# Self attention scores by 32-row products in two row groups, two heads issued as a pair

## The chip, the cores and the metric

One core of a Trainium2 chip runs the whole kernel. The metric is the device time of one execution in microseconds, the median of the runs: 1143.13 us (three runs, 1143.12 to 1143.51).

## What is computed

A decoder layer over x (8 batches of 256 rows of 128) with a context (8 x 512 x 128): causal self attention with 16 heads of 8, cross attention with 16 heads of 64, a mixture of 8 experts and a shared one, each followed by a residual sum and a layer norm. The change touches self attention alone:

```python
q, k, v = (split_heads(x @ w.T) for w in (wq, wk, wv))      # 16 heads of 8
scores = jnp.einsum('bhtc,bhkc->bhtk', q, k) * head_size ** -0.5
scores = jnp.where(causal, scores, -jnp.inf)
attn = jax.nn.softmax(scores, axis=-1)
out = jnp.einsum('bhtk,bhkc->bhtc', attn, v)
x = _layernorm(x + out.transpose(0, 2, 1, 3).reshape(B, S, d_k) @ wo.T)
```

## The kernel before

Self attention (`self_attention`, L309 to L703) goes over 8 batches; a batch has 16 heads in 4 groups (HG = 4 heads each, so i // 4 is the group of head i). Each engine works through its own list of steps in order. The lists are made by `Order` (L46): a kind of step has a count and a first due time in units of a head, the rest follow at equal distances; the list is sorted by due time modulo the 16 units of a batch, so steps of one batch stand among those of the next. The orders are at L395 (PE), L399 (DVE), L403 (ACT) and L406 (POOL). Waits are on semaphores, and an engine that waits does nothing that stands behind.

The steps of one batch:

- **T**: PE transposes the rows of x (L629), ACT copies them rounded to fp32r (xt_hi, L491), DVE makes the rest (xt_lo, step XLO, L557).
- **K, Q**, one per group: PE makes the projection as three products (L637 to L639), ACT copies a rounded version (round_kq, L496), DVE makes k_parts or q_parts of it (L562, L568). The weights are laid out so that a group's 128 rows hold four parts r of the four heads' 8 columns (part, then head, then column); `part` (L531 to L534) subtracts the rounded value in some of the parts, so that one product over the parts has nearly fp32 precision.
- **Q_HEAD**, one per head: POOL multiplies q_parts with a mask of the head's rows (head_of, L537) and writes q_head, 128 rows of which 32 aren't zero (L458).
- **S**, one per head: PE multiplies q_head with k_parts over 128 rows, two products of 256 columns, one for each half of the queries (L653). DVE masks the result and finds its extreme (`masked`, `low`, L578) in two instructions of 128 and 256 columns.
- **EXP**: ACT, two exponentials with a read of the accumulator each (L506). **PT**: PE transposes the three blocks of probabilities (L659); ACT copies those of even heads (L513), DVE those of odd heads (L585).
- **PV**, one per group: PE, 16 products in four column groups (L677). **RECIP** (DVE, L594), **WIDE** (POOL, L473), **R** (PE transposes, L685; ACT copies, L518) bring the reciprocal sums to the layout of PV's result, **NORM** (DVE, L601) multiplies. **OUT**: PE, 16 products with the output weights (L692), and DVE adds them to x (L605). **V**: PE, six products (L645 to L647), DVE copies (L553).
- **SPLIT**: POOL prepares the weights of cross attention (L465, L467).

All of PE's results but PV's go to six banks of PSUM in turn. `Turns` (L87) numbers the steps of these kinds in PE's order; the step with number n writes to bank (n + 4) % 6, and before it PE waits until the result of step n - 6 has been read (L619 to L623, `taken` at L381): S by DVE's masking, K, Q and V by DVE, R and even PT by ACT, odd PT and OUT by DVE.

PE's order for one batch in the steady state, a prime for the next batch and a comma between units: S0' PT11 Q1', S1' K1' PT12, S2' PV2 PT13 R2, V' S3' PT14, S4' PT15 Q2', S5' K2' PT0', S6' PV3 PT1' R3, S7' PT2', S8' PT3' Q3' OUT, S9' K3' PT4', S10' PV0' PT5' R0', S11' PT6' T'', S12' PT7' Q0'', S13' K0'' PT8', S14' PV1' PT9' R1', S15' PT10'.
DVE's order is, from OUT on: OUT, Q3, S9, K3, S10, PT5, RECIP, NORM0, S11, XLO, S12, PT7, Q0, S13, K0, S14, PT9, RECIP, NORM1, S15, S0, PT11, Q1, S1, K1, S2, PT13, RECIP, V, NORM2, S3, S4, PT15, Q2, S5, K2, S6, PT1, RECIP, NORM3, S7, S8, PT3.
ACT's order is, from Q3 on: Q3, EXP7, K3, PT4, EXP8, R0, EXP9, T, PT6, EXP10, Q0, EXP11, K0, PT8, EXP12, R1, EXP13, PT10, EXP14, Q1, EXP15, K1, PT12, EXP0, R2, EXP1, PT14, EXP2, Q2, EXP3, K2, PT0, EXP4, R3, EXP5, PT2, EXP6.

Of the kernel before, what the change touches and what calls it, by code (L numbers as in the profile page):

```python
# [25 lines left out]
ALU = mybir.AluOpType  # L26
# [19 lines left out]
class Order:  # L46
# [6 lines left out]
    def __init__(self, batches, units, starts, beyond=(), only=(), without=()):  # L53
        self.batches, self.beyond, self.only, self.without = batches, beyond, only, without
        due = []
        for kind, (count, first, *step) in starts.items():
            for i in range(count):
                at = first + i * (step[0] if step else units / count)
                due.append((at % units, kind, int(-(at // units)), i))
        due.sort(key=lambda d: d[0])  # L60
        self.times = [d[0] for d in due]
        self.steps = [d[1:] for d in due]
        assert all(-1 <= rel <= 1 for _, rel, _ in self.steps)
# [245 lines left out]
def self_attention(nc, sem, sb, ps, m, mem):  # L309
# [26 lines left out]
    head_of = sb(mem, "head_of", [P, HG])  # L336
# [6 lines left out]
    q_head = sb(mem, "q_head", [P, 4, S], F32R)  # L343
# [24 lines left out]
    q_head_ready = sem("a_q_head_ready")  # L368
# [12 lines left out]
    def taken(kind, batch, i):  # L381
# [14 lines left out]
        "S": (SH, -0.5), "PT": (SH, 4.75), "K": (SG, -3.5), "Q": (SG, -4), "V": (1, 2),  # L396
# [10 lines left out]
        "Q_HEAD": (SH, 1.25), "WIDE": (SG, 10.75), "SPLIT": (3, 5.5, 5)})  # L407
# [32 lines left out]
    def gpsimd(pool, between=None):  # L440
# [12 lines left out]
        def emit(kind, b, par, i):  # L453
            if kind == "Q_HEAD":
                g = i // HG
                pool.wait_ge(q_ready, b * SG + g + 1)
                wait(pool, full["S"], b * SH + i - 3)
                pool.tensor_tensor(q_head[:, i % 4, :], q_parts[:, g % 2, :].bitcast(F32),  # L458
                                   head_of[:, i % HG:i % HG + 1].broadcast_to([P, S]),
                                   ALU.mult).then_inc(q_head_ready, 1)  # L460
# [60 lines left out]
    def vector(dve, between=None):  # L521
# [9 lines left out]
        link(dve.memset(part[:, :], 0.0))  # L531
        for rows, col in ((slice(32, 64), 0), (slice(96, 128), 0), (slice(64, 96), 1), (slice(96, 128), 1)):
            last = dve.memset(part[rows, col:col + 1], -1.0)
        link(last)  # L534
        dve.wait_ge(consts, 5)

        link(dve.tensor_reduce(head_of[:, :], ident[:, :].rearrange("p (q j c) -> p j q c", q=4, j=HG),  # L537
                               AX.XY, ALU.add))
# [10 lines left out]
        def emit(kind, b, par, i):  # L549
# [15 lines left out]
            if kind == "Q":  # L565
                dve.wait_ge(qh_done, b * SG + i + 1)
                wait(dve, q_head_ready, b * SH + HG * (i - 1))
                dve.scalar_tensor_tensor(out=q_parts[:, i % 2, :], in0=round_kq[:, 1, :].bitcast(F32),  # L568
                                         scalar=part[:, 1:2], in1=bank(banks.place("Q", b, i), S),
                                         op0=ALU.mult, op1=ALU.add).then_inc(q_ready, 1)  # L570
# [39 lines left out]
    def tensor(pe, cross, between=None):  # L610
        pe.wait_ge(consts, 4)
        pe.wait_ge(loaded_w, 64)
        for i in range(2):
            for r in range(4):
                nc.tensor.transpose(ps[:, i, :].rearrange("p (g r c) -> p g r c", g=SG, r=4)[:, :, r, :],
                                    raw[:, i, :], ident[:, :])
        nc.tensor.transpose(bank(2, P), raw[:, 2, :], ident[:, :]).then_inc(wt_full, 1)
        def emit(kind, b, par, i):
# [30 lines left out]
            if kind == "S":  # L649
                pe.wait_ge(k_ready, b * SG + i // HG + 1)  # L650
                pe.wait_ge(q_head_ready, b * SH + i + 1)
                for j in range(T):
                    last = nc.tensor.matmul(bank(s, S, j * S), q_head[:, i % 4, j * P:(j + 1) * P],  # L653
                                            k_parts[:, i // HG, :], start=True, stop=True)
                last.then_inc(full["S"], 1)
# [948 lines left out]
```

## Time and profile before

| | |
|---|---|
| median of three runs | 1143.13 us |
| span of the profiled execution | 1141.7 us, so 1.43 us of the median lie around it |
| self attention | about 10 to 190 us of the span, then cross attention and the experts |
| PE, ACT, DVE, POOL busy in the whole | 96%, 64%, 77%, 47% |
| one batch of self attention | 21.23 us: ACT 20.87, PE 20.25, DVE 19.48, POOL 13.88 busy |

The rows below are of five kinds. The windows give the busy time of each engine in a stretch. The timeline gives instructions in order of time, neighbours of one kind merged into one row with their count; start and length are in us, and what stands in brackets is the idle time before and who ended it. Lengths of neighbours overlap, since an engine begins an instruction before the one ahead of it is through; what an instruction costs its engine is the distance from its start to the next start. A first product after transposes is stamped some 0.08 us early, so S or K behind transposes is best read over both. The last kind are a line's entry in the page's groups and the list of who waited for a line.

### The profile page before, as it was taken

The numbers are of one execution on the slowest core, as the hardware profiler recorded it, in microseconds if no ns is written. First come the engines' busy times: TensorE is split into PE (matmuls) and PEld (weight loads), VectorE is DVE, ScalarE is ACT, GpSimd is POOL, SyncE is SP. The second block draws the span as 40 slices with busy tenths as digits, with TensorE's granted clock in tenths as the row PEclk, the third lists the DMA queues.
The fourth block names the chain that finished last, engine by engine and source line by source line (L and its number), as shares of the span: only waits on it lengthen the run. The fifth ranks groups of instructions, "written<-read, shape, count | busy, mean of one in ns | idle before, by whom it ended". The sixth has DMA issues, their size and how long they took to land.

```text
span 1141.7 us, 27503 instructions
## 1 busy us (share of the span) xinstructions
PE 1099.8 (96%) x8781; PEld 946.0 (83%) x8781; DVE 881.5 (77%) x2789; ACT 735.3 (64%) x1755; POOL 538.2 (47%) x881
## 2 busy tenths in 40 slices
PE   6999988999999999999999999999999999999997
PEld 6888876788887887887888888788888887999997
DVE  7999998877787777777877878877878776655555
ACT  6999997767666766766665775665767565322221
POOL 4666774544564365446456445544644432410101
PEclk9999999999999999999999999999999999999999
DMA  2000011000000000000000000000000003000000
GB/s 93 7 7 11 7 44 37 3 11 1 1 1 11 1 1 11 1 1 11 2 1 1 11 2 1 1 1 2 1 2 1 2 1 91 8 10 6 6 11 11
DMA packets 14684, 12.39 MB, mean 11 GB/s; under 512 B 1360, under 2 KB 13648, under 8 KB 14416
## 3 DMA queue, kind: packets, MB, share of 16 engines
q1 hardware_dynamic: 14128, 10.43, 3.1%
q8 instruction: 75, 1.23, 0.5%
q14 instruction: 65, 0.53, 0.2%
q10 hardware_dynamic: 416, 0.20, 0.1%
HBM read 9.57 MB, written 1.05 MB: 9 GB/s over the span
## 4 chain that ended last, share of the span: by engine, by line
PE 63%; POOL 7%; issue 4%; ACT 1%; DVE 1%; POOLq 0%; DVEq 0%; ACTq 0%
PE ps L1163 12%; PE ps L1152 12%; PE ps L1146 11%; PE ps L1568 5%; POOL xk_parts L890 3%; PE ps L1549 3%; PE ps L1550 3%; PE ps L1551 3%; PE ps L1178 3%; PE ps L1136 2%; PE ps L1137 2%; PE ps L1138 2%; PE ps L1171 2%; PE ps L1118 2%; PE ps L1120 1%
## 5 line engine op out<-in xcount | busy, mean ns | idle before, releaser
L890 POOL TENSOR_TENSOR xk_parts<-k_raw,xk_parts 64x768 fp32r<-64x768 f32 x128 | 236.0, 1844 | 313.2 <-DVE xk_parts L1009 310.5
L1033 DVE CUSTOM_DVE_ANT_0 xmasked<-ps,bar 128x768 f32<-128x768 f32 x256 | 244.2, 954 | 4.3 <-issue 0.6
L946 ACT ACTIVATE xprobs<-xmasked,xlow 128x768 f32<-128x768 f32 x256 | 238.2, 931 | 1.3 <-DVE xlow L1033 1.0
L1146 PE MATMUL ps<-xk_parts,xq_parts 128*128 128x512 f32 (+1 forms) x1024 | 232.7, 349 | 2.8 <-ACT k_raw L926 1.5
L1152 PE MATMUL ps<-ident,xprobs 128*128 128x128 f32 x1536 | 215.1, 276 | 5.6 <-DVE xlow L1033 5.4
L1146 PEld LDWEIGHTS ps<-xk_parts,xq_parts 128*128 128x128 f32 x1024 | 173.7, 189 | 29.0 <-ACT k_raw L926 3.2
L1152 PEld LDWEIGHTS ps<-ident,xprobs 128*128 128x128 f32 x1536 | 168.8, 140 | 15.3 <-DVE xlow L1033 10.2
L1163 PE MATMUL ps<-xprobs_t,xvals 128*64 128x256 f32 x1536 | 179.9, 383 | 1.1 <-issue 1.1
L1163 PEld LDWEIGHTS ps<-xprobs_t,xvals 128*64 128x64 f32 x1536 | 104.8, 137 | 57.9 <-issue 11.9
L1038 DVE COPY xprobs_t<-ps 128x768 f32<-128x768 f32 x128 | 121.6, 950 | 2.0 <-PE ps L1152 2.0
L926 ACT ACTIVATE k_raw<-ps 128x768 f32<-128x768 f32 x64 | 52.0, 812 | 102.5 <-PE ps L1120 89.6
L1364 ACT ACTIVATE xvals<-ps 128x512 f32<-128x512 f32 x71 | 42.3, 598 | 114.0 <-PE ps L1551 112.8
L506 ACT ACTIVATE probs<-masked,low 128x128 f32<-128x128 f32 (+1 forms) x256 | 115.4, 464 | 0.0
L113 DVE MEMSET xspare<- 128x1 f32 x256 | 15.1, 59 | 128.5 <-issue 109.5
L952 ACT ACTIVATE xprobs_t<-ps 128x768 f32<-128x768 f32 x128 | 103.2, 806 | 1.5
L1476 DVE TENSOR_TENSOR xvals<-ps,xvals 128x512 f32<-128x512 f32 x71 | 49.0, 692 | 68.0 <-ACT xvals L1364 68.0
L958 ACT ACTIVATE xrsum_t<-ps 128x256 f32<-128x256 f32 x64 | 24.6, 385 | 112.5 <-PE ps L1171 112.5
L458 POOL TENSOR_TENSOR q_head<-q_parts,head_of 128x256 fp32r<-128x256 f32 x128 | 76.7, 616 | 37.5 <-DVE q_parts L568 37.5
L578 DVE CUSTOM_DVE_ANT_0 masked<-ps,causal 128x128 f32<-128x128 f32 (+1 forms) x256 | 79.3, 352 | 0.0
L938 ACT ACTIVATE xvals<-ps 128x768 f32<-128x768 f32 x64 | 52.0, 812 | 40.9 <-PE ps L1138 40.9
L1568 PE MATMUL ps<-w_down,xvals 128*128 128x128 f32 x568 | 74.7, 275 | 0.5 <-DVE xvals L1476 0.5
L1009 DVE CAST xk_parts<-k_raw 64x768 fp32r<-64x768 f32 x128 | 70.2, 548 | 1.2 <-ACT k_raw L926 1.2
(246 smaller groups left out, 2531.4 us busy)
## 6 DMA issues: line engine op xcount, KB each, us to landing
ctx_in<-in_ctx SPq DMA_DIRECT2D x8, 256.0 KB, 3.4
w_rest<-in_L_ffn_w SPq DMA_DIRECT2D x2, 768.0 KB, 5.7
raw_kv<-in_L_xattn_Wkv SPq DMA_DIRECT2D x1, 1024.0 KB, 5.3
out<-state SPq DMA_DIRECT2D x8, 128.0 KB, 1.8
x_in<-in_x SPq DMA_DIRECT2D x7, 128.0 KB, 2.1
raw_q<-in_L_xattn_Wq SPq DMA_DIRECT2D x1, 512.0 KB, 6.1
wout<-in_L_xattn_Wout SPq DMA_DIRECT2D x1, 512.0 KB, 3.9
keep_all<-in_mask_BxS_bk SPq DMA_DIRECT2D x1, 512.0 KB, 5.1
```

The costliest lines, as they stand in the source:

```text
L458: pool.tensor_tensor(q_head[:, i % 4, :], q_parts[:, g % 2, :].bitcast(F32), head_of[:, i % HG:i % HG + 1].broadcast_to([P, S]), ALU.mult) ...
L506: nc.scalar.activation(probs[:, i % 4, lo:hi], masked[:, r, lo:hi], ACT.Exp, scale=-1.0, bias=low[:, r, j:j + 1], accum_out=sums[:, g % 2, ...
L578: dve.tensor_tensor_reduce(masked[:, r, lo:hi], bank(s, hi - lo, j * S), causal[:, S - (hi - lo):S], 1.0, 3e38, ALU.add, ALU.min, low[:, r ...
L890: pool.tensor_tensor(k_parts[dst, i // 2 % 2, h, :], k_raw[src, :], k_parts[src, i // 2 % 2, h, :].bitcast(F32), ALU.subtract).then_inc(k_ ...
L946: nc.scalar.activation(probs[:, i % 4, :], masked[:, i % 4, :], ACT.Exp, scale=-1.0, bias=low[:, i % 4:i % 4 + 1], accum_out=sums[:, pair ...
L952: nc.scalar.activation(probs_t[:, i % 4, :, 0, :], slot(slots.place("PT", b, 2 * i), KEYS).rearrange("p (k t) -> p k t", k=KT), ACT.Copy). ...
L1033: dve.tensor_tensor_reduce(masked[:, i % 4, :], slot(slots.place("S", b, i), KEYS), bar[:, par, :], 1.0, 3e38, ALU.add, ALU.min, low[:, i ...
L1038: dve.tensor_copy(probs_t[:, i % 4, :, 1, :], slot(slots.place("PT", b, 2 * i + 1), KEYS).rearrange("p (k t) -> p k t", k=KT)).then_inc(pt ...
L1146: last = nc.tensor.matmul(slot(s, hi - lo, lo), q_parts[:, pair % 2, h, part, t * P:(t + 1) * P], k_parts[:, pair % 2, h, lo:hi], start=pa ...
L1152: last = nc.tensor.transpose(slot(s, P, j * P), probs[:, i % 4, j * P:(j + 1) * P], ident[:, :])
L1163: last = nc.tensor.matmul(ps[h * XD:(h + 1) * XD, O_BANK + i % 2, 0:S], vals[:, i // 2 % 2, j, c:c + XD], probs_t[:, (2 * i + h) % 4, j, : ...
L1568: last = nc.tensor.matmul(slot(s, D, j * D), hidden[:, i % 3, k * S + j * P:k * S + (j + 1) * P], w_down[:, i, k, :], start=(k == 0), stop ...
```

## The change

Scores are now taken over the head's own 32 rows of q_parts and k_parts, without q_head:

- The rows of a group are laid out by head, then part, then column, so that head h of a group has rows 32 h to 32 h + 31. For that the transposes of the weights write in another pattern, and `part` is made from sums over the identity (`picks`) instead of memsets.
- Q_HEAD, its buffer, its mask and its semaphore go. S waits for q_ready itself; DVE's step Q waits for S where it waited for q_head.
- `Order` can now give odd steps another due time: S of an odd head stands right behind that of the even head ahead of it (0.01 later), one unit earlier than before. S of an even head only takes its turn and waits for its bank; at the odd head the four products of both are issued, alternating between the two heads, so between two row groups and two banks. A step due between the two, which is PV at heads 2, 6, 10 and 14, stands between the wait and the products.

```diff
@@ Order.__init__
                 at = first + i * (step[0] if step else units / count)
+                if step[1:]:
+                    at = first + (i - i % 2) * step[0] + i % 2 * step[1]
@@ self_attention
-        "S": (SH, -0.5), "PT": (SH, 4.75), "K": (SG, -3.5), "Q": (SG, -4), "V": (1, 2),
+        "S": (SH, -0.5, 1, 0.01), "PT": (SH, 4.75), "K": (SG, -3.5), "Q": (SG, -4), "V": (1, 2),
...
-        "Q_HEAD": (SH, 1.25), "WIDE": (SG, 10.75), "SPLIT": (3, 5.5, 5)})
+        "WIDE": (SG, 10.75), "SPLIT": (3, 5.5, 5)})
@@ gpsimd
-            if kind == "Q_HEAD":
-                g = i // HG
-                pool.wait_ge(q_ready, b * SG + g + 1)
-                wait(pool, full["S"], b * SH + i - 3)
-                pool.tensor_tensor(q_head[:, i % 4, :], q_parts[:, g % 2, :].bitcast(F32),
-                                   head_of[:, i % HG:i % HG + 1].broadcast_to([P, S]),
-                                   ALU.mult).then_inc(q_head_ready, 1)
@@ vector
-        link(dve.memset(part[:, :], 0.0))
-        for rows, col in ((slice(32, 64), 0), (slice(96, 128), 0), (slice(64, 96), 1), (slice(96, 128), 1)):
-            last = dve.memset(part[rows, col:col + 1], -1.0)
-        link(last)
         dve.wait_ge(consts, 5)
-        link(dve.tensor_reduce(head_of[:, :], ident[:, :].rearrange("p (q j c) -> p j q c", q=4, j=HG),
-                               AX.XY, ALU.add))
+        quarters = ident[:, :].rearrange("p (j r c) -> p r j c", j=HG, r=4)
+        dve.tensor_reduce(picks[:, :], quarters, AX.XY, ALU.add)
+        link(dve.memset(part[:, :], 0.0))
+        link(dve.tensor_tensor(part[:, 0:1], part[:, 0:1], picks[:, 1:2], ALU.subtract))
+        dve.tensor_tensor(part[:, 1:2], part[:, 1:2], picks[:, 2:3], ALU.subtract)
+        link(dve.tensor_tensor(part[:, 0:1], part[:, 0:1], picks[:, 3:4], ALU.subtract))
+        link(dve.tensor_tensor(part[:, 1:2], part[:, 1:2], picks[:, 3:4], ALU.subtract))
...
-                wait(dve, q_head_ready, b * SH + HG * (i - 1))
+                wait(dve, full["S"], b * SH + HG * (i - 1))
@@ tensor
-                nc.tensor.transpose(ps[:, i, :].rearrange("p (g r c) -> p g r c", g=SG, r=4)[:, :, r, :],
+                nc.tensor.transpose(ps[:, i, :].rearrange("p (h r c) -> p h r c", h=SH, r=4)[:, :, r, :],
                                     raw[:, i, :], ident[:, :])
...
             if kind == "S":
                 pe.wait_ge(k_ready, b * SG + i // HG + 1)
-                pe.wait_ge(q_head_ready, b * SH + i + 1)
+                pe.wait_ge(q_ready, b * SG + i // HG + 1)
+            if kind == "S" and i % 2 == 1:
                 for j in range(T):
-                    last = nc.tensor.matmul(bank(s, S, j * S), q_head[:, i % 4, j * P:(j + 1) * P],
-                                            k_parts[:, i // HG, :], start=True, stop=True)
-                last.then_inc(full["S"], 1)
+                    for h in (i - 1, i):
+                        own = slice(32 * (h % HG), 32 * (h % HG) + 32)
+                        last = nc.tensor.matmul(bank(banks.place("S", b, h), S, j * S),
+                                                q_parts[own, i // HG % 2, j * P:(j + 1) * P],
+                                                k_parts[own, i // HG, :], start=True, stop=True)
+                        if j == T - 1:
+                            last.then_inc(full["S"], 1)
```

## Rows read from the trace of the kernel before

**Rows 1.** Windows: one batch; length, busy time (instructions) of PE, PEld, DVE, ACT, POOL, clock, DMA.
```profile
65.33:86.56 21.23, 20.25 (x202) 17.57 (x201) 19.48 (x108) 20.87 (x86) 13.88 (x26) 1.00 0.03 8
```

**Rows 2.** Timeline of ACT without a wait: EXP11, K0, PT8, start of EXP12.
```profile
70.42 0.39 ACT L506 ACTIVATE probs<-masked,low 128x128 f32<-128x128 f32 x1
...
71.20 0.19 ACT L506 ACTIVATION_READ_ACCUMULATOR probs<-masked,low 128x1 f32 x1
71.30 0.37 ACT L496 ACTIVATE round_kq<-ps 128x256 fp32r<-128x256 f32 x1
71.56 0.48 ACT L513 ACTIVATE probs_t<-ps 128x384 f32<-128x384 f32 x1
71.93 0.40 ACT L506 ACTIVATE probs<-masked,low 128x128 f32<-128x128 f32 x1
```

**Rows 3.** Timeline of ACT: end of EXP8 and R0.
```profile
66.83 0.19 ACT L506 ACTIVATION_READ_ACCUMULATOR probs<-masked,low 128x1 f32 x1
67.38 0.39 ACT L518 ACTIVATE rsum_t<-ps 128x256 f32<-128x256 f32 x1 [0.36 <-PE ps L685]
```

**Rows 4.** Timeline of PE: OUT, K3, PT4, PV0, PT5, R0, PT6, T.
```profile
62.68 2.02 PE L692 MATMUL ps<-wo_t,heads_t 128*128 128x128 f32 x16
...
64.78 0.28 PE L637 MATMUL ps<-xt_hi,ak_hi 128*128 128x256 f32 x1
...
65.14 0.49 PE L659 MATMUL ps<-ident,probs 128*128 128x128 f32 x3
...
65.79 0.86 PE L677 MATMUL ps<-probs_t,vals 128*32 128x256 f32 x16
66.58 0.55 PE L659 MATMUL ps<-ident,probs 128*128 128x128 f32 x3
66.96 0.38 PE L685 MATMUL ps<-ident,rsum_wide 128*128 128x128 f32 x2
...
67.42 0.49 PE L659 MATMUL ps<-ident,probs 128*128 128x128 f32 x3
67.75 0.38 PE L629 MATMUL ps<-ident,x_in 128*128 128x128 f32 x2
```

**Rows 5.** Timeline of DVE: Q3, S9, K3, PT5, reciprocal, NORM0, S11.
```profile
65.08 0.47 DVE L568 SCALAR_TENSOR_TENSOR q_parts<-round_kq,part,ps 128x256 fp32r<-128x256 f32 x1
65.48 0.29 DVE L578 CUSTOM_DVE_ANT_0 masked<-ps,causal 128x128 f32<-128x128 f32 x1
...
66.04 0.48 DVE L562 SCALAR_TENSOR_TENSOR k_parts<-round_kq,part,ps 128x256 fp32r<-128x256 f32 x1
...
67.16 0.56 DVE L585 COPY probs_t<-ps 128x384 f32<-128x384 f32 x1
67.64 0.19 DVE L594 RECIPROCAL rsum<-sums 128x8 f32<-128x8 f32 x1
67.80 0.43 DVE L601 TENSOR_TENSOR heads_t<-ps,rsum_t 128x256 f32<-128x256 f32 x1
68.15 0.29 DVE L578 CUSTOM_DVE_ANT_0 masked<-ps,causal 128x128 f32<-128x128 f32 x1
```

**Rows 6.** Timeline of DVE (S3 of the next batch) and of PE (K2).
```profile
78.93 0.29 DVE L578 CUSTOM_DVE_ANT_0 masked<-ps,causal 128x128 f32<-128x128 f32 x1
...
79.62 0.38 PE L637 MATMUL ps<-xt_hi,ak_hi 128*128 128x256 f32 x1 [0.15 <-DVE low L578]
```

**Rows 7.** Timeline of PE: the last eight of PV0's products, two blocks of four.
```profile
66.25 0.40 PE L677 MATMUL ps<-probs_t,vals 128*32 128x128 f32 x8
```

**Rows 8.** Timeline of PE: the first two products of a K after idle time.
```profile
22.09 0.38 PE L637 MATMUL ps<-xt_hi,ak_hi 128*128 128x256 f32 x1 [0.77 <-DVE low L578]
22.32 0.28 PE L638 MATMUL ps<-xt_lo,ak_hi 128*128 128x256 f32 x1
```

**Rows 9.** POOL's q_head in the page's groups, and who waited for it.
```profile
L458 POOL TENSOR_TENSOR q_head<-q_parts,head_of 128x256 fp32r<-128x256 f32 x128 | 76.7, 616 | 37.5 <-DVE q_parts L568 37.5
...
  PE ps L653: 2.0, 3
```

**Rows 10.** Timeline of DVE at the start: its first step behind the setup.
```profile
7.35 0.69 DVE L542 SCALAR_TENSOR_TENSOR aq_lo<-ps,aq_hi 128x512 fp32r<-128x512 f32 x1 [2.70 <-ACT aq_hi L482]
```

More of the change, by code:

```diff
@@ L335, in self_attention @@
     part = sb(mem, "part", [P, 2])
-    head_of = sb(mem, "head_of", [P, HG])
+    picks = sb(mem, "picks", [P, 4])
     causal = sb(mem, "causal", [P, S])
@@ L342, in self_attention @@
     q_parts = sb(mem, "q_parts", [P, 2, S], F32R)
-    q_head = sb(mem, "q_head", [P, 4, S], F32R)
     vals = sb(mem, "vals", [P, 2, T, SH, 32])
@@ L367, in self_attention @@
     qh_done, q_ready = sem("a_qh_done"), sem("a_q_ready")
-    q_head_ready = sem("a_q_head_ready")
     v_ready = sem("a_v_ready")
@@ L530, in vector @@
         dve.memset(vals[:, :, :, :, :], 0.0)
+        dve.wait_ge(consts, 5)
+        quarters = ident[:, :].rearrange("p (j r c) -> p r j c", j=HG, r=4)
+        dve.tensor_reduce(picks[:, :], quarters, AX.XY, ALU.add)
         link(dve.memset(part[:, :], 0.0))
-        for rows, col in ((slice(32, 64), 0), (slice(96, 128), 0), (slice(64, 96), 1), (slice(96, 128), 1)):
-            last = dve.memset(part[rows, col:col + 1], -1.0)
-        link(last)
-        dve.wait_ge(consts, 5)
-        link(dve.tensor_reduce(head_of[:, :], ident[:, :].rearrange("p (q j c) -> p j q c", q=4, j=HG),
-                               AX.XY, ALU.add))
+        link(dve.tensor_tensor(part[:, 0:1], part[:, 0:1], picks[:, 1:2], ALU.subtract))
+        dve.tensor_tensor(part[:, 1:2], part[:, 1:2], picks[:, 2:3], ALU.subtract)
+        link(dve.tensor_tensor(part[:, 0:1], part[:, 0:1], picks[:, 3:4], ALU.subtract))
+        link(dve.tensor_tensor(part[:, 1:2], part[:, 1:2], picks[:, 3:4], ALU.subtract))
         dve.wait_ge(loaded_w, 64)
```

## The prediction, made before the changed kernel was run

> **What bounds the kernel now.** The change lies in self attention, so I first read the windows of one whole batch of that stage, from one copy of a K projection by ACT to the next [rows 1]: 21.23 us, ACT busy 20.87, PE 20.25, DVE 19.48, at full clock. Busy times overlap their successors, so the bound is read from start to start. In a stretch of ACT without a wait [rows 2] an EXP head takes 71.30 - 70.42 = 0.88, a copy of 256 columns 0.26, a PT copy 0.37. A batch has 16 EXP, 8 K or Q, 4 R, 8 PT and one T: 14.08 + 2.08 + 1.04 + 2.96 + 0.26 = 20.42 us. ACT is the bound, and it waits only 0.8 us in a batch. The largest wait is for R0, shortly after PE's output burst [rows 3]: 0.55 from a read of the accumulator to the next start where 0.09 is normal (71.30 - 71.20 is like it), so 0.46. Next, PE from start to start [rows 4]: three transposes 0.33, R 0.22, a K chain of three 0.36, so the two products of a head's S are 67.42 - 66.96 - 0.22 = 0.24. OUT and one S together take 2.10, so OUT 1.86 (16 x 0.11 = 1.8). Last, DVE [rows 5]: masking a head 0.56, PT copy 0.47, K or Q 0.40, NORM 0.35, reciprocal 0.11 at best.
>
> The rule on which this prediction turns is that of the banks. All of PE's outputs but PV take six banks in PE's own order, and a step waits until DVE or ACT has read the output six turns before. The trace shows such a wait: K2's turn follows S3's by six, DVE starts on S3 at 78.93 and PE starts K2 at 79.62 [rows 6]. So a head's bank is free 0.69 after DVE starts on it.
>
> **What is removed.** POOL loses 128 q_head products of about 0.62 each; all of PE's waits for them come to 2.0 us in the kernel [rows 9]. What is queued behind them on POOL, WIDE and SPLIT, can only come earlier. DVE's wait ahead of a Q (now for S itself) asks for a group whose scores DVE has masked long before. The other setup on DVE, some small operations, lies before a 2.70 us wait for ACT [rows 10]: nothing. Together at most about 1 us is won, some 0.3 of it at the start.
>
> **The pair on PE.** Four products of 32 rows replace two times two of 128. The trace has no row groups. The nearest rows are PV's: its four column groups run together (16 products in 0.79 [rows 4]), and the last two blocks run from 66.25 to 66.58 [rows 7, 4], 0.33 where two steps of 0.11 would be 0.22, so changing back to the whole array costs about 0.1; going in costs 65.79 - 65.14 - 0.33 - 0.24 = 0.08. After an idle time the weights are not loaded ahead, and a first product takes 0.23 where 0.12 is normal [rows 8]. Bounds for a pair: 0.24 (two run together, no change of mode) to about 0.8 (0.47 one after the other, plus in, out and unhidden weights). I take two together as PV's do, 0.24, plus 0.11 for the weights where PE has waited just before, plus 0.09 on leaving; entering is hidden, since PE then stands waiting for a bank. TensorEngine Tiling (Array Packing) of the Trainium skill, Tiling Modes, says that a change of tiling mode drains the engine; PV's rows agree for column groups, and with row groups exempt from it the time below would be 1163 instead of 1166.
>
> **What the new order does to the banks.** This is the dear part. Sorted by due time, PE's order is now: S8 S9 PT3 Q3 OUT K3 PT4 S10 PV0 S11 PT5 R0 PT6 T S12 S13 PT7 Q0 K0 PT8 S14 PV1 S15 PT9 R1 PT10 S0 S1 PT11 Q1 K1 PT12 S2 PV2 S3 PT13 R2 V PT14 S4 S5 PT15 Q2 K2 PT0 S6 PV3 S7 PT1 R3 PT2 and again. An even S only waits for its bank; the pair is issued at the odd one. Without PV, six turns back: S10 waits for S9, S13 for S11, S15 for S13, PT11 for S15, S3 for S1, S5 for S3, S7 for S5, S9 for S6, PT3 for S7. Before, S10 waited for PT3 and PT11 for S14. DVE's order is unchanged, and DVE takes each of these heads late, between waits of its own. While PE stands at an S it can do none of the PT, R, Q that follow, for which ACT waits. I walk through one batch, laid on the old times, with the durations above; ACT reads 0.20 after PE is through (67.38 after 66.96 + 0.22), and DVE reads an ACT copy 0.42 after its start (67.80 after 67.38) [rows 3 to 5].
>
> (a) OUT to R0. OUT ends at 64.54 as before (64.78 less S9's 0.24 [rows 4]); S9 no longer stands behind it, so K3 ends at 64.90, PT4 at 65.23 (before: 65.47). Then S10 wants S9's bank. DVE reaches S9 only after the sum of OUT and Q3, at 65.48 [rows 5], so the bank is free at 66.17: PE idles 0.94. PV0 0.08 + 0.79 gives 67.04, the pair 0.35 gives 67.39, leaving, PT5 and R0 0.09 + 0.33 + 0.22 give 68.03, ACT reads at 68.22 instead of 67.38. ACT itself is through EXP8 at 66.71 (before 66.83 + 0.09 [rows 3], less some 0.2 that it waited for K3 and PT4): it waits 1.51.
> (b) R0 to Q0. On DVE S10 begins at 67.59 (before: 66.44), then PT5 and the reciprocal, NORM0 at 68.72, S11 at 69.06, freed at 69.75; pair and leaving to 70.19, PT7 0.33, Q0 0.36: 70.88, ACT 71.07. ACT's own work (R0, EXP9, T, PT6, EXP10) ends at 70.88: wait 0.19.
> (c) Q0 to Q1. PT11 waits for S15, which follows NORM1 on DVE, which needs ACT's R1 (73.7): PT9, reciprocal and NORM1 keep DVE until 74.61, S15 is freed at 75.30, PT11 (0.05 for weights) and Q1 end at 76.04, ACT can read at 76.23; its 5.05 us of work since Q0 end at 76.12: 0.11.
> (d) Q1 to Q2. DVE Q1 at 76.65, S1 at 77.05, freed 77.74; pair and leaving to 78.18, PT13 and R2 to 78.73, V's six products to 79.40, DVE's copy of V, NORM2 and S3 to start at 80.22, freed 80.91; pair and leaving 81.35, PT15 and Q2 82.04, ACT 82.23. ACT's 5.03 us end at 81.26: wait 0.97.
> (e) Q2 to the next OUT. DVE Q2 at 82.65, S5 83.05, freed 83.74; pair; S6 on DVE 84.28, PT1, reciprocal, NORM3, S7 at 85.76, freed 86.45; PT3 with 0.05 for weights 86.83, Q3 87.19, OUT 88.98. ACT reads K3 at 89.53, its own work would allow 88.5.
>
> The next OUT thus ends at 88.98 instead of 64.54 + 21.23 = 85.77, near enough **3.2 us more a batch**. By ACT: 20.42 + 1.51 + 0.19 + 0.11 + 0.97 + 1.1 = 24.3, the same. Seven bursts of OUT (batches 0 to 6) fall into a following batch: 7 x 3.2 = 22.4. The last batch keeps (a), +0.8; against it stands the gain of about 0.9 above. Sum on the profiled execution: span 1141.7 + 22.4 = 1164.1. The median of the runs, 1143.13, lies 1.43 above that span, so **1165.6 us**. Where it may be off: leaving a pair costs 0 to 0.15 in four places on this path (a batch 24.1 to 24.7, so 1163 to 1168); any slack that I have not seen makes the waits shorter. If only half of them came, 1154.
>
> **Rivals.** *The pair is won and the banks cost nothing* (faster). For it: S9 leaves the place behind OUT, so K3 and R0 come 0.24 earlier, ACT's wait in [rows 3] falls by that, and POOL no longer holds S up: 1143.1 - 7 x 0.24 - 1.0 = 1140.4. It decides if S9's bank is free when PE is through PT4, 0.94 earlier than DVE's row allows. Against it: DVE's S9 stands behind OUT and Q3 in its own order, and [rows 6] shows that PE does wait. TensorE: Matmul & The Clock Gate of the Trainium skill, Part 3, reports four 32-row products in row groups at 3.07 times the speed; this is the case in which such a gain would reach the end. No row here shows it.
> *The waits fall into PE's idle time* (no change). PE's steps add to some 19 us of 21.2, so about 2 us a batch are free. Then only the dearer pairs ahead of OUT and R0 remain, 0.2 more than one S each (0.44 against 0.24), less S9's 0.24: some 0.2 x 7 = 1.4, less 1.0: 1143.5. Against it: the idle time lies elsewhere, ACT has no more than 0.8 us of waits to hide anything in.
> *The products don't run together* (slower still, the change not doing what it says). If weights and products of two row groups go one after the other, a pair takes 0.47; 0.23 more at five or six pairs on the path above is 1.3 a batch: 1174.6. Nothing in the trace excludes it, but PV's column groups do run together, 16 products in 0.79 [rows 4].
>
> **How the numbers follow.** Forecast, with its own bounds of 1154 to 1172: 0.73. Products not together: 0.13. No cost of banks: 0.06. Idle time covers it: 0.08. A measurement of this kernel tells some 0.2% (2.3 us) from no change. The forecast and the second give slower, 0.86; faster is 0.06, same 0.08. For 8 in 10 I leave out the two cheap rivals and the tails beyond: 1152 to 1176.
>
> **What will show it.** In the changed profile PE should wait for DVE's low (L578) at the pairs, at the PV behind an even S and at PT3 and PT11, where before it did so at K. ACT's waits should grow to about 3.5 to 4 us a batch, at R (on PE), at Q and K (on PE), with the batch at 24 to 24.5 us. The pair should show starts a few ns apart in twos and about 0.1 lost behind it. Cross attention from about 190 on should be only shifted. I am wrong if the batch stays within 0.3 us of 21.2, if PE's waits for DVE don't grow, or if the pair takes over 0.5 by its starts.

## The result, and the profile after

The changed kernel takes **1182.51 us** (median of four runs, 1180.32 to 1185.46), beside 1143.12 for the kernel before on the same chip: a ratio of 1.0345, 95% interval 1.033 to 1.0361, or 39.4 us slower. Forecast were 1165.6 us and a range of 1152 to 1176. The sign and the waits at the banks were as forecast, the size was not. The profiled execution took 1185.46 us, 1.8 of it outside its span of 1183.7.

First the same view as [rows 1], windows of one batch from K3's copy on ACT to the next; the columns are length, busy time of PE, weight loads, DVE, ACT and POOL, granted clock, DMA share and GB/s.

```profile
50.95:77.71 26.76, 21.54 (x202) 16.86 (x201) 20.30 (x109) 21.48 (x85) 4.53 (x10) 0.94 0.02 7
104.54:130.01 25.47, 20.05 (x203) 15.73 (x201) 20.30 (x109) 21.49 (x86) 4.53 (x10) 1.00 0.03 7
```

These two batches take 26.76 and 25.47 us for 21.23, though ACT is busy hardly longer (21.5 for 20.87) and PE, at full clock, as long as before (20.05 for 20.25). No engine is the bound now: they wait for each other. POOL's 13.9 us have become 4.5, and nothing came of it. The first row has a mean clock of 0.94, the second 1.00; more of that below.

Who waits, on PE, between 40 and 190 us (us in total, times, longest):

```profile
PE ps L650 <- DVE low L572: 15.7, 12, 1.6
PE ps L658 <- DVE low L572: 7.1, 11, 0.8
PE ps L676 <- DVE low L572: 4.9, 6, 1.0
```

L650 is now the line of a pair, L658 PT, L676 PV, and L572 DVE's masking: 27.7 us of waits for a bank whose head DVE has not masked yet. Next come PE's timeline from OUT on, to set beside [rows 4], and DVE's starts on S9, S10 and S11 in the same stretch, to set beside [rows 5, 6]. The clock is full in both:

```profile
48.61 1.95 PE L691 MATMUL ps<-wo_t,heads_t 128*128 128x128 f32 x16
50.31 0.36 PE L631 MATMUL ps<-xt_hi,ak_hi 128*128 128x256 f32 x1
...
50.75 0.49 PE L658 MATMUL ps<-ident,probs 128*128 128x128 f32 x3
52.02 0.86 PE L676 MATMUL ps<-probs_t,vals 128*32 128x256 f32 x16 [0.78 <-DVE low L572]
52.81 0.50 PE L650 MATMUL ps<-k_parts,q_parts 32*128 32x256 f32 x4
53.24 0.55 PE L658 MATMUL ps<-ident,probs 128*128 128x128 f32 x3
53.62 0.38 PE L684 MATMUL ps<-ident,rsum_wide 128*128 128x128 f32 x2
...
54.17 0.38 PE L623 MATMUL ps<-ident,x_in 128*128 128x128 f32 x2
55.91 0.50 PE L650 MATMUL ps<-k_parts,q_parts 32*128 32x256 f32 x4 [1.36 <-DVE low L572]
56.34 0.55 PE L658 MATMUL ps<-ident,probs 128*128 128x128 f32 x3
```

```profile
51.33 0.29 DVE L572 CUSTOM_DVE_ANT_0 masked<-ps,causal 128x128 f32<-128x128 f32 x1
53.47 0.29 DVE L572 CUSTOM_DVE_ANT_0 masked<-ps,causal 128x128 f32<-128x128 f32 x1
54.91 0.29 DVE L572 CUSTOM_DVE_ANT_0 masked<-ps,causal 128x128 f32<-128x128 f32 x1
```

After PT4 PE stands at the turn of S10 until DVE, behind OUT and Q3, has masked S9 (from 51.33). PV0 then starts 0.69 after that start, as in [rows 6]. The pair of S12 and S13 needs the bank of S11 (masked from 54.91) and starts 1.00 after that start, not 0.69. The pair itself is as expected: from its first product to the next step 53.24 - 52.81 = 0.43.

What ACT feels of it, in the batch at full clock (idle time in brackets, where it is marked; the normal distance is some 0.09 more), beside [rows 3]:

```profile
104.51 0.38 ACT L489 ACTIVATE round_kq<-ps 128x256 fp32r<-128x256 f32 x1 [0.89 <-PE ps L633]
107.61 0.38 ACT L511 ACTIVATE rsum_t<-ps 128x256 f32<-128x256 f32 x1 [1.41 <-PE ps L684]
110.84 0.38 ACT L489 ACTIVATE round_kq<-ps 128x256 fp32r<-128x256 f32 x1 [0.46 <-PE ps L633]
122.60 0.38 ACT L489 ACTIVATE round_kq<-ps 128x256 fp32r<-128x256 f32 x1 [1.17 <-PE ps L633]
129.98 0.38 ACT L489 ACTIVATE round_kq<-ps 128x256 fp32r<-128x256 f32 x1 [0.89 <-PE ps L633]
```

These are K3, R0, Q0, Q2 and the next K3, so four big waits a batch where the kernel before had the one at R0.

The second thing is new. Windows around one of eight stretches, 31 us in all between 20 and 230 us, in which the granted clock is 0.50, that is the 1.2 of the two levels of 1.2 and 2.4 GHz:

```profile
64.00:68.00 4.00, 2.58 (x22) 2.12 (x22) 3.03 (x15) 3.79 (x16) 1.30 (x3) 1.00 0.00 2
68.00:71.40 3.40, 3.40 (x22) 2.82 (x24) 2.54 (x13) 1.81 (x8) 0.00 (x0) 0.50 0.02 5
71.40:75.00 3.60, 2.83 (x36) 1.96 (x24) 2.76 (x18) 2.88 (x14) 0.62 (x1) 1.00 0.00 0
```

Ahead of the fall PE had been busy for 2.58 of 4.00 us, with a wait of 1.37 for DVE's masking in it; at half clock it does 22 products in 3.4 us. Such a wait is not enough by itself, as pair128 below shows.

Where the time went is read from DVE's sums behind OUT (first and last start of the eight), before and after:

```profile
L605 DVE TENSOR_TENSOR state<-ps,x_in x8: 424/425/426, 43.5 to 194.0; 128x256 f32<-128x256 f32 x8
```

```profile
L599 DVE TENSOR_TENSOR state<-ps,x_in x8: 424/425/425, 50.6 to 236.5; 128x256 f32<-128x256 f32 x8
```

The first comes 7.1 us later, the last 42.5; behind it (cross attention and experts) the rest is equal, 1183.7 - 236.5 = 947.2 for 1141.7 - 194.0 = 947.7. All of the loss lies in self attention. The starts of all eight sums in us, from the timelines, also for the run filler below:

| batch | 0 | 1 | 2 | 3 | 4 | 5 | 6 | 7 |
|---|---|---|---|---|---|---|---|---|
| before | 43.52 | 64.74 | 85.97 | 107.20 | 128.65 | 151.16 | 174.88 | 194.02 |
| changed | 50.59 | 77.36 | 104.16 | 129.63 | 157.67 | 186.22 | 214.01 | 236.45 |
| filler | 49.31 | 74.31 | 99.16 | 124.08 | 149.97 | 175.69 | 202.09 | 223.80 |

A period is the time from one sum to the next. The kernel before, at full clock throughout, has longer periods towards the end too (22.51 and 23.72 for 21.23), so not all that lengthens the later ones is the change's. The changed kernel's third period, 25.47, is the one of its first six without half clock; the first two, with one stretch of it each, last 26.8.

### The profile page after: what moved, and what is told of

It reads as the page before. It is cut to its first block, busy times and chain, and to the rows that moved or that the text cites. A ratio compares the mean times of both kernels' runs of the same rounds, so it can differ in the third digit from the quotient of the medians.

```text
span 1183.7 us, 27311 instructions
## 1 busy us (share of the span) xinstructions
PE 1111.4 (94%) x8781; PEld 941.8 (80%) x8781; DVE 886.8 (75%) x2789; ACT 739.9 (63%) x1755; POOL 463.4 (39%) x753
## 4 chain that ended last, share of the span: by engine, by line
PE 61%; POOL 7%; issue 4%; ACT 1%; DVE 1%; POOLq 0%; DVEq 0%; ACTq 0%
PE ps L1162 12%; PE ps L1151 11%; PE ps L1145 11%; PE ps L1567 5%; POOL xk_parts L889 3%; PE ps L1548 3%; PE ps L1549 2%; PE ps L1550 2%; PE ps L1177 2%; PE ps L1135 2%; PE ps L1136 2%; PE ps L1137 2%; PE ps L1170 2%; PE ps L1117 1%; PE ps L1119 1%
## 5 line engine op out<-in xcount | busy, mean ns | idle before, releaser
L466 POOL TENSOR_TENSOR rsum_wide<-ones,rsum 128x256 f32<-128x256 f32 x32 | 19.7, 616 | 169.4 <-DVE rsum L588 169.4
L572 DVE CUSTOM_DVE_ANT_0 masked<-ps,causal 128x128 f32<-128x128 f32 (+1 forms) x256 | 80.1, 354 | 0.6 <-issue 0.6
L658 PE MATMUL ps<-ident,probs 128*128 128x128 f32 x384 | 70.9, 299 | 9.0 <-DVE low L572 9.0
```

The source lines that it names most:

```text
L572: dve.tensor_tensor_reduce(masked[:, r, lo:hi], bank(s, hi - lo, j * S), causal[:, S - (hi - lo):S], 1.0, 3e38, ALU.add, ALU.min, low[:, r ...
L658: last = nc.tensor.transpose(bank(s, P, j * P), probs[:, i % 4, j * P:(j + 1) * P], ident[:, :])
```

## The experiments

The theory: PE's new list and DVE's old one no longer fit, so that PE stands at bank turns; the half clock follows from these waits and adds to the loss. The rivals: the pair (32-row products, changes of mode) is dear in itself; the half clock is a cause of its own. All ratios are to the kernel before on the same chip.

| run | us | ratio, 95% interval | first and last sum behind OUT |
|---|---|---|---|
| dve_early | 1179.58 | 1.0326 (1.029 to 1.0363) | 51.4, 227.9 |
| pairs_early | 1205.52 | 1.054 (1.0525 to 1.0554) | 53.5, 257.0 |
| matched | 1148.24 | 1.0051 (1.0032 to 1.0069) | 46.8, 198.4 |
| pair128 | 1182.26 | 1.0342 (1.0324 to 1.0359) | 49.5, 231.6 |
| single32 | 1183.64 | 1.0345 (1.0322 to 1.0368) | 63.0, 233.6 |
| filler | 1172.82 | 1.0257 (1.0242 to 1.0273) | 49.3, 223.8 |
| matched_by_head | 1149.23 | 1.0048 (1.0033 to 1.0063) | 47.0, 200.5 |
| matched128 | 1152.43 | 1.008 (1.0065 to 1.0095) | 46.0, 202.1 |
| matched_tuned | 1147.30 | 1.0036 (1.0024 to 1.0049) | 46.8, 197.3 |
| matched_warm | 1147.37 | 1.0038 (1.0026 to 1.005) | 45.8, 198.2 |
| pairs_best | 1141.74 | 0.9985 (0.9976 to 0.9994) | 44.2, 192.5 |
| before_three | 1140.55 | 0.9975 (0.9965 to 0.9985) | 43.6, 191.0 |

**DVE's list alone (dve_early).**

```diff
 dve_order
-        "S": (SH, -0.5),
+        "S": (SH, -1.75),
```

> One number differs from the changed kernel: DVE's own S starts 1.25 units earlier in DVE's list (first due time -1.75 for -0.5), so that DVE masks S8 and S9 ahead of OUT and Q3, and S11, S13 and so on as much earlier. Pairs, products, row groups and PE's list are untouched. Theory of the bank turns (PE stands at a turn because DVE masks the head six turns back late): the waits of PE for DVE's low at S10, S13, PT11, S5 and PT3 (0.8, 1.4, 0.6, 1.4 and 0.6 us in a batch of the changed kernel) all but go, a batch falls to 21.1 to 21.8 us, the time to 1142 to 1149 us. Theory of the pair (changes of mode and 32-row products cost the time): nothing of it is changed, 1178 to 1186 us.

1179.58 us: nearly nothing won. The clock is 1.00, and a batch takes 25.5 us, as in the changed kernel at full clock. The expectation failed, and the rows say why. PE, then DVE, behind OUT:

```profile
102.86 0.86 PE L676 MATMUL ps<-probs_t,vals 128*32 128x256 f32 x16
103.64 0.50 PE L650 MATMUL ps<-k_parts,q_parts 32*128 32x256 f32 x4
...
105.41 0.55 PE L658 MATMUL ps<-ident,probs 128*128 128x128 f32 x3 [0.56 <-DVE k_parts L556]
```

```profile
104.31 0.29 DVE L572 CUSTOM_DVE_ANT_0 masked<-ps,causal 128x128 f32<-128x128 f32 x1
...
104.87 0.48 DVE L556 SCALAR_TENSOR_TENSOR k_parts<-round_kq,part,ps 128x256 fp32r<-128x256 f32 x1
```

PE no longer waits for S9; PV0 and the pair come at once. But DVE's S10 now stands ahead of K3 in DVE's list, PE does PV0 before the pair, so DVE stands at S10 until 104.31, K3 comes at 104.87, and PT6, whose turn follows K3's by six, waits for that. Moving one list moved the waits to another step of the same kind.

**PE's pairs alone (pairs_early).**

```diff
 pe_order
-        "S": (SH, -0.5, 1, 0.01),
+        "S": (SH, -0.75, 1, 0.01),
```

> The other half of the run with both lists moved, alone: the changed kernel with the pairs a quarter of a unit earlier in PE's list (-0.75), ahead of the PV that stood between wait and products, and DVE's list as in the kernel before. If the loss is a matter of how PE's and DVE's lists fit together: the bank waits stay, since DVE still masks S9 behind OUT and Q3, and now PV (0.8 us), which until here ran after the first half of the wait, stands behind the pair as well, with R and PT behind it: 0.8 at one to two of the four places of a batch that ACT feels, 26 to 27 us a batch, 1186 to 1197 us, no faster than the changed kernel. If the place of the pair in PE's list was the cause by itself: 1148 to 1155 us.

1205.52 us, beyond the expected 1197: the slowest of all, with 35.4 us of waits at the pairs where the changed kernel had 15.7. A batch at full clock takes 28.4 us where 26 to 27 were expected; the rest is half clock (a mean of 0.87 from 60 to 110 us).

```profile
PE ps L650 <- DVE low L572: 35.4, 31, 1.7
PE ps L658 <- DVE low L572: 6.4, 9, 0.8
```

**Both lists (matched).**

```diff
 pe_order
-        "S": (SH, -0.5, 1, 0.01),
+        "S": (SH, -0.75, 1, 0.01),
 dve_order
-        "S": (SH, -0.5),
+        "S": (SH, -1.5),
```

> The changed kernel with two numbers moved: the pairs start a quarter of a unit earlier in PE's list (-0.75 for -0.5), which puts each pair ahead of the PV that stood between its wait and its products, and DVE's S one unit earlier (-1.5 for -0.5), ahead of OUT and Q3. Theory (the loss is that PE's and DVE's lists no longer fit each other; the run with DVE's S alone moved lost as much, because DVE then stood at S10 with K3 behind it while PE was still at PV0): with both moved the bank of S9 is free when PE is through PT4, DVE's S10 finds its pair done and K3 follows; no wait over 0.5 us is left on PE, ACT bounds the batch again at 21.2 to 21.8 us, the clock stays at 1.00: 1141 to 1148 us. Rival, the price of the changes of mode as the bound (a head alone took 0.34 more of PE than before in the run without pairs, a pair by that 0.1 more than two heads before, 0.8 a batch on PE's 19 to 20): not above 1150. Rival, the pair itself (0.43 and what it does to its neighbours) costs the time: 1175 to 1185.

1148.24 us. Two numbers, each of which alone wins next to nothing or loses 23 us, together give back 34.3 of the 39.4 us with every pair and every 32-row product in place. The first of PE's waits in the same stretch as above, then a batch from one sum behind OUT to the next:

```profile
PE ps L631 <- DVE xt_lo L551: 4.7, 6, 0.8
PE ps L650 <- DVE low L572: 3.4, 6, 1.5
```

```profile
68.30:90.00 21.70, 19.95 (x203) 15.64 (x201) 19.54 (x108) 20.91 (x86) 4.55 (x10) 1.00 0.03 8
```

Waits at PV and PT for DVE's masking are gone, ACT bounds the batch again (20.91 of 21.70), the clock is full. Of the 4.9 us that remain, the first OUT has 3.2 (46.76 for 43.52); from first to last it is 151.6 us for 150.5.

**Pairs without row groups (pair128).** The kernel before with PE's due times of the changed kernel and products over 128 rows:

```diff
-        "S": (SH, -0.5),
+        "S": (SH, -0.5, 1, 0.01),
...
+            if kind == "S" and i % 2 == 1:
                 for j in range(T):
-                    last = nc.tensor.matmul(bank(s, S, j * S), q_head[:, i % 4, j * P:(j + 1) * P],
-                                            k_parts[:, i // HG, :], start=True, stop=True)
-                last.then_inc(full["S"], 1)
+                    for h in (i - 1, i):
+                        last = nc.tensor.matmul(bank(banks.place("S", b, h), S, j * S),
+                                                q_head[:, h % 4, j * P:(j + 1) * P],
+                                                k_parts[:, i // HG, :], start=True, stop=True)
+                        if j == T - 1:
+                            last.then_inc(full["S"], 1)
```

> The kernel before, with only PE's order changed: S is due in pairs as in the changed kernel, the products are those of before, over 128 rows of q_head, with POOL's products and no row groups, so no change of mode. A pair is four products of 0.11 to 0.12, 0.47 us, for the 0.43 of the changed kernel. Bank turns: the same waits in the same places, 0.05 more at each of some six pairs on the path, 0.3 a batch: 1176 to 1190 us, and PE waits for DVE's masking as in the changed kernel. Pair: without row groups nothing is lost, 1143 to 1150 us.

1182.26 us, the changed kernel's time without one 32-row product. PE's waits, 40 to 190 us:

```profile
PE ps L657 <- DVE low L580: 9.2, 7, 1.6
PE ps L657 <- POOL q_head L460: 8.7, 7, 1.6
PE ps L683 <- DVE low L580: 4.9, 6, 1.0
PE ps L665 <- DVE low L580: 4.7, 11, 0.6
```

The same places wait for DVE's masking. Part of its loss is its own, though: POOL can't have an odd head's q_head ready a unit earlier. And the clock stays full, here from 50 to 200 us:

```profile
50.00:200.00 150.00, 117.60 (x1126) 97.42 (x1124) 117.20 (x621) 122.62 (x484) 85.47 (x175) 1.00 0.05 14
```

So that its time is the changed kernel's to 0.3 us is partly luck: it has 8.7 us of waits for POOL where the changed kernel has stretches at half clock. The run shows that pairing alone, at full clock and without row groups, brings the waits and most of the loss, not the split to the last us. It also shows that waits of this length alone (1.42 us ahead of the pair at 81.09) don't bring the clock down in this run. The lag of 1.00 is here as well, with products over 128 rows: DVE starts on S11 at 80.06, the pair at 81.09.

**Row groups without pairs (single32).**

```diff
-        "S": (SH, -0.5, 1, 0.01),
+        "S": (SH, -0.5),
...
-            if kind == "S" and i % 2 == 1:
+            if kind == "S":
                 for j in range(T):
-                    for h in (i - 1, i):
+                    for h in (i,):
```

> The changed kernel with PE's order of before: each head's two products over its own 32 rows are issued at their own due time, so 16 changes of mode a batch for 8, and no two row groups at a time. Bank turns: PE waits for DVE as in the kernel before, and what is left is the price of the changes of mode: 0.08 to 0.1 going in and as much going out, 16 times, is 2.6 to 3.2 us of PE a batch, of which the some 2 us that PE had free cover most; 0.6 to 1.8 us a batch are left, seven times: 1147 to 1156 us. Pair (the row groups themselves are dear): twice as many changes of mode, over 1182 us. If they cost nothing: 1141 to 1143 us, POOL's products being gone.

1183.64 us, against 1147 to 1156 by the theory: a miss, and not by bank turns, for PE doesn't wait here at all. Two rows of windows, in the first and in later batches, and PE's steps in a later one:

```profile
30.00:50.00 20.00, 20.00 (x95) 13.86 (x95) 11.12 (x54) 12.15 (x45) 2.61 (x6) 1.00 0.00 0
60.00:110.00 50.00, 49.73 (x409) 37.04 (x409) 42.07 (x222) 43.64 (x176) 9.30 (x21) 1.00 0.03 7
```

```profile
78.46 0.55 PE L658 MATMUL ps<-ident,probs 128*128 128x128 f32 x3
78.94 0.49 PE L650 MATMUL ps<-k_parts,q_parts 32*128 32x256 f32 x2
79.36 0.55 PE L658 MATMUL ps<-ident,probs 128*128 128x128 f32 x3
```

One S and one PT take 79.36 - 78.46 = 0.90 here, 0.24 + 0.33 = 0.57 in the kernel before: a head by itself costs PE 0.33 more, 16 times 5.3 us a batch, and PE, at 19 before, becomes the bound (49.73 busy in 50.00; a batch takes 24.5). TensorEngine Tiling (Array Packing) of the Trainium skill, Tiling Modes, says that a change of mode drains the engine; the trace agrees, and this 0.33 is what going in and out costs here. My range came from 0.08 to 0.1 each way; with the weights that are then not loaded ahead it is nearly twice that. That makes most of the 20.1 us from first to last sum; 4.6 of them lie in the last period, with the half clock shown below. The other 19.5 lie in front of the first sum (63.0 for 43.5): until 53 us PE's products take nearly twice their time (95 in 20 us, 409 in 50 later). Later the granted clock falls once more, with PE hardly idle ahead of it and DVE's masking nowhere waited for:

```profile
213.00:217.00 4.00, 3.55 (x23) 2.40 (x21) 3.02 (x16) 3.66 (x13) 1.30 (x3) 1.00 0.00 0
217.00:227.00 10.00, 9.83 (x61) 7.05 (x62) 4.86 (x22) 6.53 (x26) 2.90 (x3) 0.50 0.01 2
```

So 32-row products are cheap only as pairs: four cost 0.43 where two do.

**The clock (filler).** Useless work on PE where it would stand:

```diff
+        FILL = {("S", 10): (5, 1, 0), ("S", 13): (10, 1, 0), ("PT", 11): (4, 0, 1),
+                ("S", 5): (10, 1, -2), ("PT", 3): (4, 0, -1)}
...
+                if isinstance(b, int) and b > 0:
+                    n, place, normed = FILL.get((kind, i), (0, 0, None))
+                    if normed is not None:
+                        pe.wait_ge(heads_ready, b * SG + normed)
+                    for _ in range(n):
+                        nc.tensor.transpose(ps[:, O_BANK + place, 0:P], ident[:, :], ident[:, :])
```

> The changed kernel with work added: in batches 1 to 7 PE transposes the identity into the unused bank of PV while it would stand at S10 (5 times), S13 (10), PT11 (4), S5 (10) and PT3 (4); at 0.11 us each they take 0.55, 1.1, 0.44, 1.1 and 0.44 us, less than the waits there (0.8, 1.4, 0.6, 1.4, 0.6). Nothing reads the results. Theory that the half clock (eight stretches of 3.4 us at 1.2 GHz between 20 and 230 us in the changed kernel) is a second loss, which follows from PE's waits: the granted clock stays at 1.00, every batch takes the 25.5 us of the one that had no such stretch in place of 27.2 on average: 1182.5 - 6 x 1.75 = 1172 us, 1168 to 1175. If the clock does not hang on the waits, or costs nothing because PE waits anyway: 1180 to 1188 us.

1172.82 us, 9.7 less by doing more, at the upper part of what was expected. A batch, and PE's waits between 40 and 190 us:

```profile
74.30:99.20 24.90, 23.93 (x236) 19.29 (x235) 20.27 (x108) 21.50 (x85) 4.54 (x10) 1.00 0.02 7
```

```profile
PE ps L684 <- DVE low L572: 1.6, 6, 0.4
PE ps L658 <- DVE low L572: 1.0, 4, 0.4
```

The clock is 1.00, and the first six periods take 152.8 us for 163.4. ACT still is not served earlier by the banks, so 30 us of the loss stay. Not all of the gain is the clock's, though: this batch takes 24.9 us where the changed kernel at full clock has 25.47, because the pairs now start 0.69 after DVE and not 1.00 (78.63 to 79.32, 90.03 to 90.72). That is 0.6 a batch, some 3.5 us in six periods, and leaves some 7 for the half clock. So the half clock is a second loss that goes when PE's waits are filled; by pair128 and single32 it is not a consequence of the waits alone. What in the 32-row products has to do with it was not tried.

**Alternation (matched_by_head).**

```diff
-                for j in range(T):
-                    for h in (i - 1, i):
+                for h in (i - 1, i):
+                    for j in range(T):
```

> The run with both lists moved, with one thing more: inside a pair both products of the even head come first and then both of the odd head, so the row groups don't alternate product by product. If two row groups run together only when their products are neighbours, the first and the last product run alone and only the two in the middle together: a pair takes 0.33 for 0.22 by its starts, 0.11 x 8 = 0.9 us of PE a batch; PE is then at some 21 us and the batch 0 to 0.8 us longer: 0 to 6 us over the run with alternation. If products of different row groups run together however they stand, no difference (within 2 us); if nothing runs together, 0.44 for 0.22 in both runs.

1149.23 us for 1148.24, no difference. A pair and the step behind it:

```profile
87.04 0.51 PE L650 MATMUL ps<-k_parts,q_parts 32*128 32x256 f32 x4
87.47 0.55 PE L658 MATMUL ps<-ident,probs 128*128 128x128 f32 x3
```

0.43 as with alternation. The last sum comes 2.1 us later than in the run with alternation, behind a stretch at half clock near 190 us in this execution; the medians of the two are equal within their spread. But the trace also shows that the edit did not change in which order the products ran: the two that report a head's end start third and fourth (87.264 and 87.270, the first two at 87.040 and 87.047), so the heads still run two and two. What the order of running would cost was thus not tried. TensorE: Matmul & The Clock Gate of the Trainium skill, Part 3, gives the starts of products in distinct row groups as about 4 ns apart; the trace agrees: in the changed kernel's pair at 52.81 two and two start 3 and 4 ns apart.

**Row groups or not, in lists that fit (matched128).** Edit: pair128 with the two due times of matched, and POOL's Q_HEAD due at -0.75 for 1.25.

> The kernel before with pairs and with both lists moved as in the run above, products over 128 rows of q_head, no row groups and no change of mode; POOL's q_head are due two units earlier, since the odd head of a pair needs its own earlier. It tells what the 32-row products are worth in an order that suits pairs. If the changes of mode eat what two row groups win (pair 0.48 here; 0.43 and 0.15 on entering there): within 3 us of the run above. If the row groups win 0.24 a pair, 1.9 us of PE a batch: 5 to 13 us slower than it. If POOL can't keep up, PE waits for q_head and it is slower for that.

1152.43 us, 4.2 above matched: between the two expectations. The row groups may be worth something in a pair, but this run also keeps POOL's products, for which PE still waits 2.9 us between 40 and 190 us, so how much of the 4.2 is theirs stays open.

**What is left (matched_tuned, matched_warm, pairs_best, before_three).** matched_tuned is matched with five due times moved:

```diff
 pe_order
-        "T": (1, -5), "R": (SG, 9.75), "PV": (SG, 9.5), "OUT": (1, 24),
+        "T": (1, -5.75), "R": (SG, 9.75), "PV": (SG, 9.75), "OUT": (1, 24),
 dve_order
-        "XLO": (1, -5.25), "RECIP": (SG, 5.75), "NORM": (SG, 10), "OUT": (1, 23.5),
+        "XLO": (1, -5.75), "RECIP": (SG, 4.75), "NORM": (SG, 10), "OUT": (1, 24.0),
```

matched_warm is matched with work added at the start:

```diff
+                for _ in range({("Q", 0, 0): 10, ("S", 0, 0): 4}.get((kind, b, i), 0)):
+                    nc.tensor.transpose(ps[:, O_BANK, 0:P], ident[:, :], ident[:, :])
```

pairs_best has both, but of the due times only T, PV and XLO; before_three is the kernel before with these three.

> The run with both lists moved, with five more due times: PE's T -5.75 and PV 9.75, DVE's XLO -5.75, RECIP 4.75 and OUT 24. They bring the reciprocal (and with it R) forward and take XLO off the place between S11 and S12. If what is left of ACT's waits there (about 0.8 us a batch in the kernel before) goes in part: batch 20.8 to 21.1 us, 2 to 4 us below the run above, 1137 to 1143 us, which would be faster than the kernel before. If not, the same within 1 us.

> The run with both lists moved, with work added at the start: 10 transposes of the identity ahead of the first Q, where PE waits 2.3 us for x, and 4 ahead of the first S, into the bank of PV, which nothing reads. In the kernel before, PE's products go over to full speed at 16.9 us, in the run with both lists moved only at 20.9 (steps of 0.11 us for transposes in place of 0.21), and its first OUT comes 3.3 us later than before (46.8 for 43.5). If the late full speed is that loss: full speed before 17 us, first OUT at 44 to 45, 1145 to 1146.5 us. If not: 1147.5 to 1149 us.

> What the runs so far point to for pairs: both lists moved, the work added at the start, and three more due times (PE's T -5.75 and PV 9.75, DVE's XLO -5.75; the run with five of them had batches of 21.1 to 21.3 us for 21.6, and lost 2 us at the end because its OUT on DVE stood behind a step of cross attention, which is left where it was here). 1148.2 less 6 x 0.4 less the 2 to 3 us of the start: 1142 to 1145 us, so about level with the kernel before. If the changes of mode bound PE: 1146 or more.

> The kernel before, no pairs, no 32-row products, with only the same three due times moved (PE's T -5.75 and PV 9.75, DVE's XLO -5.75). It tells whether what the due times win has to do with the change. If ACT's waits of the kernel before at R0 and at T (0.8 us a batch) go in part: batch 20.7 to 21.0, 1139 to 1142 us, faster than both kernels. If not: 1143 us.

matched_tuned: the first batches take 21.1 to 21.3 us, a little above the 20.8 to 21.1 expected, and the time is 1147.30 where 1137 to 1143 was expected, because DVE's OUT at 24 stood behind a step of cross attention at the end: PE begins the last OUT at 192.72, and DVE sums only at 197.3 (196.31 and 198.4 in matched). matched_warm: 1147.37, hardly anything, with the first sum at 45.8. Its work at the start did bring full speed at once, but then the granted clock fell:

```profile
12.00:14.00 2.00, 2.00 (x16) 1.59 (x15) 2.00 (x15) 1.56 (x7) 0.35 (x1) 1.00 0.60 178
14.00:16.00 2.00, 1.19 (x7) 0.99 (x7) 1.77 (x13) 1.80 (x9) 0.00 (x0) 0.64 0.06 19
16.00:24.00 8.00, 7.69 (x37) 6.54 (x37) 5.73 (x35) 5.52 (x22) 0.62 (x1) 0.50 0.00 1
```

so the loss at the start is not shown to be the late full speed alone. matched128 speaks against it: its products run in steps of 0.11 from 15.7 us on, and its first sum, too, comes only at 46.0, though it also waits for POOL there. pairs_best, 1141.74, is the fastest with the change, a little under the kernel before. before_three, 1140.55, is faster still, with no pair and no 32-row product. The three due times win by themselves (batches of 20.8 us for 21.2), so what pairs_best wins is theirs and not the change's.

## Why the prediction was right in kind and short in size

- **The bank turns, the order and the places: right.** PE waits for DVE's low at the pairs, at PV and at PT, in the places that the walk named, and ACT at R, Q and K. matched shows that these waits are the loss: with both lists moved they go and with them 34 of 39 us.
- **(a) OUT to R0: right.** ACT waits 1.41 + 0.09 = 1.50 there, 1.51 was the sum. (e), the wait for the next K3, is 0.98 for 1.0 to 1.1.
- **(b) and (d): mis-sized, the term that failed first.** Q0's wait is 0.56 for 0.19, Q2's 1.27 for 0.97 ((c), Q1, 0.17 for 0.11). The term is "a head's bank is free 0.69 after DVE starts on it". That held for PV0 (51.33 to 52.02) but not for the pairs S12 with S13 and S4 with S5, the first of their groups: 54.91 to 55.91, 1.00. Behind the bank's wait stand two more in PE's list, for the new group's k_ready and q_ready (L644, L645); in the trace PE's queue takes them at 55.70 and 55.81 and loads weights at 55.88. With 128-row products it is 1.03 (pair128); in filler, where PE takes these waits before the bank is free, it is 0.69. So it is these waits and not the row groups. 0.31 more at two pairs a batch is 0.6. With 0.1 each ahead of R1, R2, R3 and Q3, which I had at nothing, and some 0.2 in longer steps, a batch at full clock takes 25.47, where 24.3 to 24.4 was forecast.
- **The clock: put at nothing.** The walk took full clock for granted because the trace of before shows it throughout. The six periods behind the first OUT take 163.4 us, 10.6 more than six of 25.47; the kernel before has 4.0 of that by itself (131.4 for six of 21.23), so some 6.6 are the half clock's, near the 7 that filler gives.
- **"Seven bursts of OUT fall into a following batch", and a last batch of +0.8: wrong.** Of (a) to (e) only (a) hangs on OUT; the rest befalls batch 0 too. The first OUT came 7.1 us later, where the sum had nothing; 3.8 of it went with the lists in matched, what the rest is stays open. The part from the last but one OUT to the last cost 22.4 us for 19.1, so 3.3.
- **The sum of the profiled execution:** forecast were 22.4 us, measured 42.5. Of the 20 between them 7.1 lie at the start, 6.2 are six batches at 25.47 for 24.4, and some 6.6 are the clock. The last part, 3.3, is near the 3.2 forecast for a period.
- **The pair: right.** 0.24 + 0.11 + 0.09 = 0.44 was taken, 0.43 measured: 0.22 from the first two products to the second two (52.81 to 53.03), which is one step of 0.11 and 0.11 for weights not loaded ahead, as in [rows 8], and 0.21 to the next step, which is a step and 0.10 for leaving.
- **The rivals.** "The products don't run together" falls (two and two start 3 and 4 ns apart), though the pair at 0.43 wins little over two heads before (0.48). "The banks cost nothing" and "the waits fall into PE's idle time" fall by ACT's four waits. The range ended at 1176 because its sum had nothing for the start and nothing for the clock, and 0.69 for every bank.

## What to carry to other kernels

When steps of one engine's list are moved, list for each turn of a shared buffer which engine frees it and where that stands in that engine's own list, and move both lists together: here each half alone was worthless or worse. To tell a change of order from a change of instructions, run the order with the old instructions; to tell it from the clock, fill the waits with useless work, and compare batches at full clock, since the filling can change more than the clock. And test whatever tuning comes up in passing on the kernel before too, lest its gain be booked to the change.

## What the runs showed of the hardware that was not expected

- With waits of 0.6 to 1.4 us on PE, five a batch, the granted clock fell to half in eight stretches; with 33 transposes a batch in these waits it stayed at 1.00. With waits as long but products over 128 rows (pair128) it stayed at 1.00 from 50 to 200 us as well; with 32-row products and hardly a wait (single32) it fell at 217 us. What decides is open.
- In single32 PE was busy without a gap from 20 to 50 us and yet ran at half speed until 53: products of 256 columns started 0.22 us apart at 46 us (46.40, 46.62) and 0.11 at 55 (55.38, 55.49), while the granted clock in the rows reads 1.00. At the start of this program the step between products tells the speed, the rows do not. Whether the 32-row products kept it there was not tried.
- Two products over two row groups start 3 to 7 ns apart in the pairs at 52.81 and 87.04, and whether a pair is issued head by head or alternating, the trace has them run two and two, with 0.22 us from the first two to the second two.
- A wait that follows in PE's list on the one that blocks costs some 0.11 us even when it has long been met: a pair behind two of them starts 1.00 us after DVE begins to mask, and 0.69 without.
